# Single-head attentions of layers 0 and 3, and the maxima of layer 2, on another schedule

### What does this kernel compute?

```python
# layer 0: one head
q = query @ Wq + bq ; k = key @ Wk + bk ; v = value @ Wv + bv
scores = einsum('bqd,bkd->bqk', q, k) / sqrt(128)
scores = (scores - mean) / (std(ddof=1) + 1e-8)     # over the 1500 keys
attn = softmax(scores + where(mask, -1e-32, 0))
out = tile(attn @ v, 16) @ Wout + bout
# layer 3: one head, rows of query, key and value layer-normed
q, k, v = ln(query, ln1), ln(key, ln2), ln(value, ln3)
out = ln(softmax(q k^T / inv_scale_factor) @ v, ln4)
# layer 1: 16 heads of 64 over the context, query mask
# layer 2: causal self-attention, then 16 heads of 8 over the context
x = x + L0_xattn(layernorm(x), ctx, ctx, mask) ; x = x + L0_ffn(layernorm(x))
x = x + L1_xattn(layernorm(x), ctx, mask)      ; x = x + L1_ffn(layernorm(x))
x = x + L2_xattn(layernorm(x), ctx)            ; x = x + L2_ffn(layernorm(x))
x = x + L3_xattn(layernorm(x), ctx, ctx)       ; x = x + L3_ffn(layernorm(x))
```

### What does the change do?

- **Layer 0, preparation.** The input comes in four loads, the weights, the mask and the first four pairs of keys are issued beside it, and the preparation that does not need the normed tokens is done ahead of the layer norm. The 64 shift products become 32, with the common term added on VectorE. Queries and shifts are computed inside `paired_head`, behind the first key transposes. The output weights are loaded at the start too, and the chained steps behind the loop become two engine programs.
- **Layer 3, preparation.** The column loads and the first five pairs of keys are issued ahead of the layer norm. The weights of the second norm go into the centring matrix.
- **`paired_head`.** Scores of the next pair come ahead of the transposes of this pair's probabilities; the exponentials are three instructions, one a bank, each with its own semaphore step. In layer 3 the row scaling is GpSimd's alone, ScalarE makes the bias, and VectorE copies the transposed probabilities.
- **Layer 1** now computes the row statistics of all 32 sequences (12 `bn_stats` and 5 small steps each on VectorE, one power on GpSimd) and keeps them for layer 3.
- **Layer 2, second attention.** The slots of the maxima are moved, three of the 12 units of a sequence are done one sequence earlier, and the output's first steps come at slots 2 and 6 in place of 0 and 1. ScalarE gets one more wait.

```diff
-def paired_head(nc, c, name, ctx_dram, q_pad, o_all, mode):
...
+    def load(self, sp, n):
+        for k in range(2):
+            for p0, p1 in ((0, 112), (112, KP)):
+                sp.dma_start(self.ctx[n % self.R][p0:p1, k, :, 0:D], self.dram[2 * n + k, p0:p1]
+                             ).then_inc(self.loaded[n % self.R], 16)
+    def wait(self, eng, n):
+        eng.wait_ge(self.loaded[n % self.R], 64 * (n // self.R + 1))
+def paired_head(nc, c, name, ring, q_pad, o_all, mode):
     normed = mode["kind"] == "normed"
     P = B // 2
-    R = 5 if normed else 4
+    R, ctx = ring.R, ring.ctx
...
-                        if g == 0 and not normed:
-                            pe.wait_ge(ctx_loaded[n % R], 64 * (n // R + 1))
+                        if normed and i == 0:
+                            pe.wait_ge(rows_done, 2 * n + k + 1)
                         elif g == 0:
-                            pe.wait_ge(rows_pool, n + 1)
-                        elif g == G and normed:
-                            pe.wait_ge(rows_act, n + 1)
+                            ring.wait(pe, n)
...
-                    wait(pe, exp_done, n)
                     for i in range(3):
+                        wait(pe, exp_done, 3 * (n - 1) + i + 1 if n else 0)
                         for k in range(2):
                             m = pe.matmul(s_ps[64 * k:64 * k + 64, i * 512:i * 512 + 500], q_pad[:, 2 * n + k, :],
                                           ctxT[n % 2][:, k, i * 500:(i + 1) * 500], start=True, stop=True,
                                           skip_group_check=True, tile_position=(0, 64 * k))
-                    m.then_inc(s_done, 1)
+                        m.then_inc(s_done, 1)
-                    if g == 0:
-                        pe.wait_ge(exp_done, n + 1)
+                    pe.wait_ge(exp_done, 3 * n + g + 1)
...
-                pe.wait_ge(consts_ready, 2)
                 turned_keys(0, range(2 * G))
+                for n in range(NCH):
+                    mode["query"](pe, n, q_ps[n]).then_inc(q_made, 1)
+                mode["shifts"](pe, pt_ps[1]).then_inc(shift_made, 1)
+                pe.wait_ge(q_ready, NCH)
                 scores(0)
                 turned_keys(1, range(2 * G))
+                pe.wait_ge(shift_ready, 1)
+                pe.wait_ge(consts_ready, 1)
                 for n in range(P):
-                    turned_probs(n, 0)
-                    turned_probs(n, 1)
                     scores(n + 1)
                     if n >= 1:
                         out_turned(n - 1)
+                    turned_probs(n, 0)
+                    turned_probs(n, 1)
+                    turned_keys(n + 2, (0, 1, 2, 3))
+                    weighted(n, 0)
                     turned_probs(n, 2)
-                    turned_keys(n + 2, (0, 1))
-                    weighted(n, 0)
-                    turned_keys(n + 2, (2,))
+                    turned_keys(n + 2, (4,))
                     weighted(n, 1)
-                    turned_keys(n + 2, (3, 4, 5))
+                    turned_keys(n + 2, (5,))
                     weighted(n, 2)
                 out_turned(P - 1)
...
+                    if normed:
+                        shift = mode["shift"][:, n:n + 1]
+                        act.activation(tmp[:, 0:1], top[:, 3:4], ACT.Identity, bias=shift).then_inc(bias_step, 1)
+                        act.wait_ge(bias_step, 2 * n + 1)
+                        act.activation(bias[n % 2][:, :], tmp[:, 0:1], ACT.Identity, bias=shift, scale=-1.0
+                                       ).then_inc(bias_step, 1)
+                        act.wait_ge(bias_step, 2 * n + 2)
                     kw = {} if normed else {"scale": scale[n % 2][:, :]}
-                    act.activation(probs[n % 2][:, :].rearrange("p (i n) -> p i n", i=3), scores_of(s_ps), ACT.Exp,
-                                   bias=bias[n % 2][:, :], **kw).then_inc(exp_done, 1)
+                    for i in range(3):
+                        act.activation(probs[n % 2][:, i * 500:(i + 1) * 500], s_ps[:, i * 512:i * 512 + 500], ACT.Exp,
+                                       bias=bias[n % 2][:, :], **kw).then_inc(exp_done, 1)
...
                 def rows(n):
+                    ring.wait(pool, n)
+                    for k in range(2):
+                        part = ctx[n % R][:, k, :, 0:D]
+                        pool.tensor_tensor(part, part,
+                                           c["row_rstd"][:, (2 * n + k) * KT:(2 * n + k + 1) * KT].rearrange(
+                                               "p (t o) -> p t o", o=1).broadcast_to([KP, KT, D]),
+                                           ALU.mult).then_inc(rows_done, 1)
...
+                    if normed:
+                        dve.tensor_copy(probsT[n % 2][:, 4 * g:4 * g + 4, :],
+                                        pt_ps[u % 2][0:KP, :].rearrange("p (t q) -> p t q", t=4)).then_inc(pt_read, 1)
+                        return
...
                 for n in range(P):
-                    if not normed:
-                        turned(n, 0)
-                        turned(n, 1)
                     if n >= 1:
                         normalise(n - 1)
-                    score_stats(n + 1)
-                    if not normed:
-                        turned(n, 2)
+                    if normed:
+                        maxima(n + 1)
+                        turned(n, 0)
                     else:
-                        row_stats(n + 3)
+                        moments(n + 1)
+                        turned(n, 0)
+                        scales(n + 1)
+                    turned(n, 1)
+                    turned(n, 2)
                 normalise(P - 1)
...
+def layer0_begin(nc, c, i, w, ring, factor, q_pad, shift):
...
+                for k in ("wqT", "wkT", "bq", "bk"):
+                    sp.dma_start(w[k][:, :], i[f"L0_{k}"]).then_inc(heads_loaded, 16)
+                sp.dma_start(mask[:, :, :], i["mask_k"]).then_inc(mask_loaded, 16)
+                for n in range(ring.R):
+                    ring.load(sp, n)
+                for k in ("wvT", "wo", "bv", "bo"):
+                    sp.dma_start(w[k][:, :], i[f"L0_{k}"]).then_inc(out_loaded, 16)
...
+                pe.wait_ge(heads_loaded, 64)
+                pe.matmul(g_ps[:, 0:D], w["wqT"][:, :], w["wkT"][:, :], start=True, stop=True)
+                pe.matmul(k_ps[:, 0:1], w["wkT"][:, :], w["bq"][:, :], start=True, stop=True)
+                pe.wait_ge(wide, 1)
+                pe.matmul(b_ps[:, 0:1], w["wqT"][:, :], w["bk"][:, :], start=True, stop=True)
+                pe.matmul(b_ps[:, 1:2], w["bq_wide"][:, :], w["bk"][:, :], start=True, stop=True).then_inc(made, 1)
...
+            def _(dve):
+                dve.tensor_scalar(centre[:, :], c["centre"][:, :], col["inv"][:, :], col["w2"][:, :], ALU.mult,
+                                  ALU.mult).then_inc(scaled, 1)
+                dve.wait_ge(scaled, 1)
+        def query(pe, n, ps):
+            return pe.matmul(ps[:, 0:CH], centre[:, :], c["hT"][:, n * CH:(n + 1) * CH], start=True, stop=True)
...
                         slot(1)
+                        if first and k < 4:
+                            statistics(k // 2, k // 2, 1, range(6 * (k % 2), 6 * (k % 2) + 6))
+                        elif not last and 4 <= k < 10:
+                            statistics(2 * p + 2, 0, p + 2, range(2 * (k - 4), 2 * (k - 4) + 2))
+                        elif not last and k >= 10:
+                            statistics(2 * p + 3, 1, p + 2, range(3 * (k - 10), 3 * (k - 10) + 3))
                 for u, (kind, k) in enumerate(PROLOGUE):
                     unit(kind, k, -1, 1, u, u + 1)
...
-    MAXSLOT = (0, 2, 5, 7, 10, 12, 15, 17, 20, 22, 25, 27)
-    PLAN = [(MAXSLOT[n], "max", n, f"m{n % 2}", 1) for n in range(MAXU)]
+    MAXSLOT = (28, 31, 34, 2, 3, 7, 10, 14, 18, 20, 23, 25)
+    EARLY = 3
+    PLAN = [(MAXSLOT[n], "max", n, f"m{n % 2}", 2 if n < EARLY else 1) for n in range(MAXU)]
+    PLAN += [(1, "query", 0, "u", 2), (12, "out", 0, "u", -1), (21, "negmax", 0, "u", 1), (30, "negmax", 1, "u", 1)]
     PLAN.sort(key=lambda x: x[0])
...
                             act.wait_ge(sum_step, STEPS * b + added(t - RP))
+                        elif b > 0 and t + RP < KT - 1:
+                            act.wait_ge(sum_step, STEPS * (b - 1) + added(t + RP))
                     act.wait_ge(scores_full, HALVES * b + s + 1)
...
-                        if s == 0 and b > 0:
+                        if s == 2 and b > 0:
                             own_heads(b - 1)
-                        if s == 1 and b > 0:
+                        if s == 6 and b > 0:
                             divide(b - 1)
                         for s_, kind, k, f, n in planned(b):
```

More of the change, by code:

```diff
@@ L102, in load_constants @@
     c["hT"] = glob.sb("hT", [128, T])
[L103 to L140, removed]
     return c
@@ L867, in _ @@
             def _(sp):
[L868 to L874, removed]
```

(114 more changed lines are left out.)

341 lines of the change are left out of this document (142 added, 199 removed).

### What did one profiled run look like?

The page is one execution under the profiler, slowest core; times in us unless marked ns, Lnnn a source line. Parts: engine busy times, 40 slices in busy tenths (PEclk is TensorE's granted clock), DMA queues, the critical chain, the costliest instruction groups (busy, mean ns, idle before and its releaser), DMA issues. The chain is left out here.

```text
span 3927.4 us, 78414 instructions
## 1 busy us (share of the span) xinstructions
PE 3336.1 (85%) x30730; PEld 2389.5 (61%) x30730; DVE 2396.6 (61%) x4681; ACT 1865.8 (48%) x3454; POOL 1176.7 (30%) x738
## 2 busy tenths in 40 slices
PE   5977986999999999999996999599999993338859
PEld 4644545888778888888874777255555542225544
DVE  2435554777666666666763444588888865646635
ACT  1423333555555555555543554266666651115536
POOL 0003541111111111111103211277777760025517
PEclk7998997999999999999997999599999995558979
DMA  4640002001100010000101665333333310044300
GB/s 74 129 91 36 1 6 65 33 33 41 41 33 33 33 48 33 33 33 33 41 15 46 236 237 223 81 93 86 93 86 92 87 40 7 0 78 95 79 26 10
DMA packets 155778, 253.62 MB, mean 65 GB/s; under 512 B 11301, under 2 KB 114994, under 8 KB 155154
## 3 DMA queue, kind: packets, MB, share of 16 engines
q1 hardware_dynamic: 155410, 248.49, 22.4%
HBM read 173.82 MB, written 74.65 MB: 63 GB/s over the span
## 5 line engine op out<-in xcount | busy, mean ns | idle before, releaser
L1716 DVE TENSOR_SCALAR_CACHE_REDUCE L_p<-L_score,L_cols 128x1500 f32<-128x1500 f32 x224 | 398.7, 1780 | 382.6 <-PE L_score L1552 382.6
L1655 ACT CAST L_pthi<-L_pt 125x512 bf16<-125x512 f32 x672 | 350.8, 594 | 544.1 <-PE L_pt L1561 544.0
L1998 ACT ACTIVATE L2b_p<-L2b_score 125x448 f32<-125x448 f32 x768 | 392.0, 542 | 300.9 <-PE L2b_score L1913 293.7
L1572 PE MATMUL L_acc<-L_chi,L_pthi 125*128 125x128 bf16 x2688 | 462.0, 219 | 0.4 <-DVE L_attn L1736 0.4
L1574 PE MATMUL L_acc<-L_chi,L_ptlo 125*128 125x128 bf16 x2688 | 461.6, 219 | 0.0
L1573 PE MATMUL L_acc<-L_clo,L_pthi 125*128 125x128 bf16 x2688 | 461.5, 219 | 0.0
L1729 DVE TENSOR_TENSOR L_ptlo<-L_pt,L_pthi 125x512 bf16<-125x512 f32 x672 | 418.2, 678 | 1.1 <-ACT L_pthi L1655 1.1
L1639 ACT ACTIVATE L_p<-L_p,L_least 128x1500 f32<-128x1500 f32 x224 | 350.2, 1564 | 7.2 <-DVE L_p L1716 5.2
L1561 PEld LDWEIGHTS L_pt<-ident,L_p 128*125 128x125 f32 x2688 | 332.3, 190 | 33.4 <-issue 1.3
L1561 PE MATMUL L_pt<-ident,L_p 128*125 128x128 f32 x2688 | 334.0, 275 | 0.5 <-ACT L_p L1639 0.4
L2069 DVE TENSOR_REDUCE L2b_max<-L2b_m 112x1 f32<-112x1000 f32 x256 | 301.7, 1192 | 43.5 <-PE L2b_m L1894 43.4
(11 more groups left out here) (625 smaller groups left out, 7243.9 us busy)
## 6 DMA issues: line engine op xcount, KB each, us to landing
L2b_kst<-L_keys SPq DMA_DIRECT2D x96, 375.0 KB, 5.6
L_ctx<-dram_ctx SPq DMA_DIRECT2D x32, 750.0 KB
L_ct<-L_ct SPq DMA_DIRECT2D x32, 750.0 KB
L2a_ct<-L_ct SPq DMA_DIRECT2D x32, 750.0 KB, 14.4
L_keys<-L2a_kout SPq DMA_DIRECT2D x32, 750.0 KB, 7.7
L_values<-L2a_vout SPq DMA_DIRECT2D x32, 750.0 KB
L2b_vin<-L_values SPq DMA_DIRECT2D x32, 750.0 KB
L0x_ctx<-dram_ctx SPq DMA_DIRECT2D x32, 672.0 KB
```

The costliest lines, as they stand in the source:

```text
L1572: pe.matmul(acc, pt_hi[k % 2][:, t, :], c_hi[half][:, t, :], start=(t == 0), stop=False)
L1655: act.copy(pt_hi[k % 2][:, 4 * j:4 * j + 4, :], pt_ps[j][0:KP, :].rearrange("p (t q) -> p t q", t=4)).then_inc(hi_done, 1)
L1716: dve.tensor_scalar(probs[k % 2][:, :].rearrange("p (i n) -> p i n", i=3), score_ps[:, :].rearrange("p (i n) -> p i n", i=3)[:, :, 0:500], ...
L1998: act.activation(probs[t % RP][:, half * 2 * GW:(half + 1) * 2 * GW], score_ps[half][0:KP, 0:2 * GW], ACT.Exp).then_inc(exp_done, 1)
```

### How fast was the old version?

| | |
|---|---|
| median of 3 runs | 3923.96 us (3915.29 to 3927.44) |
| profiled execution | 3929.24 us, span 3927.4 us |
| TensorE busy | 3336.1 us (85%) |
| VectorE busy | 2396.6 us (61%) |
| ScalarE busy | 1865.8 us (48%) |
| GpSimd busy | 1176.7 us (30%) |
| mean granted TensorE clock | 0.903 |

### Did it help?

The kernel now needs 2.8% less time.

The changed kernel takes 3811.3 us (median of 4 runs, 3808.37 to 3816.38) against 3920.3 us beside it: ratio 0.9722, 95% interval 0.9701 to 0.9743. The profiled execution has a span of 3807.3 us, 120.1 us under the span before.

| stretch | before, us | after, us | won, us |
|---|---|---|---|
| start to layer 0's first key transpose | 69.8 | 48.8 | 21.0 |
| from there to layer 0's output products | 205.1 | 188.4 | 16.7 |
| from there to layer 1's first scores | 368.5 | 364.0 | 4.5 |
| layer 1, first to last scores | 1393.3 | 1406.3 | -13.0 |
| from there to layer 2's first maxima | 471.4 | 468.4 | 3.0 |

A forecast was written before the change was run, and what follows sets the result against it. It took the two single-head loops as bound by TensorE with gaps, with bare stretches around them: 3924 - 41 - 55 + 5 - 5 = 3828, and 3825 us with the clock rising sooner; range 3780 to 3868 us.

The forecast's parts named there:

- the clock's 3 us: Prologues of layers 0 and 3: the clock rises a little sooner, taking the forecast from 3828 to 3825 us.
- Layer 0, 41 us forecast: Layer 0: 25 us from the preparation, 7 from output weights loaded early, about 9 from the loop; sum 41.
- The start was to give 25: Layer 0's preparation: the idle 10 us, some 10 us of shift products and about 5 us of chained preparation go.
- their 10 us: Layer 0's preparation: halving the 64 small shift products on TensorE takes away some 10 us.
- The loop was to give 9: Layer 0's single-head loop: half of its 10% of gaps closes, about 9 of some 190 us.
- the output weights 7: Layer 0: loading the output weights early wins 7 us.
- Layer 3, 55 us forecast: Layer 3: 25 us from the preparation, 27 from the loop, 3 behind the loop; sum 55.
- the idle 20 us and some of the preparation, [...] say 25: Layer 3 before its loop: TensorE's idle 20 us and some preparation go, less first row scaling and late query step: 25.
- Layer 3's loop, 27 us forecast: Layer 3's loop: without 75.7 us of VectorE statistics, 16 pairs go from about 13.7 us to 12 each, saving 27.
- Layer 1, 5 us loss forecast: Layer 1: some 105 us of added statistics mostly hide in VectorE's 382.6 us idle before reading scores; 5 us lost.
- Layer 2, 5 us won forecast: Layer 2: TensorE is 96% busy, so replanning can close only the remaining 4%; 5 us won.
- The slower end (3945 us): Layers 1 and 2: statistics lose 0.5 us on each of 224 tiles, 112 us, and layer 2's maxima 5; slower 0.04.

### Why was the prediction right in its total, and where its terms were off?

The forecast was 3825 us (96 us won by its terms, and 3 by the clock, against 3924), in a range from 3780 to 3868 us; measured were 3811.3 us against 3920.3, 109 us won. The terms below are those of the profiled executions, which differ by 120 us; 3.0 of these lie between layers 1 and 2, where nothing was forecast, and the clock's 3 us can't be told apart from the other terms. The main cause of the outcome: two loops lost their gaps.

- Layer 3's single-head loop fell from 13.28 to 10.23 us a pair (44.2 us with its begin). TensorE had waited 2.3 us in each pair for keys that GpSimd scales, and GpSimd for VectorE's variances; after the change TensorE doesn't wait for GpSimd, and its granted clock in the loop is 1.00 in place of 0.91. With the statistics and the power put back into the loop one execution took 3942.2 us, 17.77 us a pair, but in an order that the kernel before didn't have.
- Layer 2's second attention fell from 21.79 to 20.35 us a sequence (44.2 us). TensorE had waited for VectorE's reading of the maxima twice a sequence, 0.4 us each; these waits are gone. With the slots of the maxima and the places of the output steps put back together the kernel took 3848.5 us, 21.80 us a sequence.

That the total fell into the range was partly luck: two large errors went against each other. The forecast had nothing for what the early loads cost, 55 us: with one pair of keys early the kernel took 3755.4 us, and with layer 1's new wait taken away as well 3743.2, both below the range. And layer 2 gave 34 us more than its term.

- **Layer 0, 41 us forecast: 42.2 measured, by luck of errors that cancel.** The start was to give 25 and gave 21.0: the shift products gave more than their 10 us (they ran from 32.4 to 49.7 us before, and for 1.8 us after), but SyncE's hold took 23.4 us back; with one early pair the start gives 44.4. The loop was to give 9 and gave 16.7, although it now begins with the query step, and the output weights 7 and gave 4.5. "If half of its 10% of gaps closes" was too careful: TensorE is 97% busy now. With the late scores put back the pair took 10.43 us in place of 10.21, and TensorE's wait for copied keys stayed closed, so most of the 0.88 us a pair comes with the new places of the transposes. With the old places of the key transposes and the early scores a pair took 11.32 us, by a new wait; with one exponential in place of three it took 10.22.
- **Layer 3, 55 us forecast: 48.8 measured (2.1 + 44.2 + 2.5).** The term "the idle 20 us and some of the preparation, [...] say 25" failed: 2.1 us came. The idle time was not taken away but moved ahead of the layer norm. A pair of keys is 2 x 125 x 12 x 128 x 4 bytes = 1.54 MB, five pairs are 7.7 MB, and at the 202 GB/s that the memory traffic showed meanwhile 38 us of transfer. SyncE, which must issue all of it before the block can end, was held for 36.4 us (3394 to 3430 us), and all engines with it. With only one pair early this stretch gave 33.9 us. The whole kernel then took 56 us less than the changed one, both layers together, and with none early 3771.0 us.
- **Layer 3's loop, 27 us forecast: 44.2 measured.** The forecast took 13.7 us a pair before and "layer 0's 12 us" after, both averages over a stage with its begin; the pairs themselves took 13.28 and, in layer 0, 11.09 us. The mechanism (statistics and their chain out of the loop) fits the wait that went; the size was set by the wrong pace, as both loops now run at 10.2 us with TensorE 97% busy. 24 statistics of a constant tile put on VectorE in each pair, which nobody waits for, cost 1.13 us a pair; what the chain and the new order are worth each was not separated.
- **Layer 1, 5 us loss forecast: 13.0 measured.** VectorE's idle 382.6 us did take up most of the statistics (279.7 us are left). The loss was mostly a wait that the forecast left out: GpSimd's second half of the context split stood behind the statistics in the first pair, and TensorE behind it for 8.0 us, once. With that wait moved to the loads layer 1 took 1392.9 and 1396.8 us, against 1393.3 before the change; what went beyond the 8.0 us no row names.
- **Layer 2, 5 us won forecast: 39.1 measured (44.2 in the loop less 5.1 in a longer begin).** The step that failed was that, with TensorE 96% busy, "replanning can close only the remaining 4%, and I take 5 us won". The 4% were 28 of 703 us already. And the busy share hid more: from 2600 to 2800 us TensorE ran 2145 products after the change and 2011 before, a ratio of 1.067 at the same clock of 1.00, and 21.79 us to 20.35 us a sequence is 1.071. Most of what was hidden stood in the score products: 465 of them after and 441 before filled the same 74.7 us that count as busy.
- **The slower end (3945 us) was aimed at the right places with the wrong price.** The statistics lost 13.0 us in all, and not 0.5 us on each of 224 tiles. But layer 2's slots could have done it by themselves: with only one half of that change the kernel took 3944.4 or 3928.7 us.

### What carries over to other kernels?

Loading early inside a block that ends in a barrier makes the barrier wait for the issuing engine; put only what the issuing engine can hand over by then into it (here one pair, 6.4 us), and let the rest be issued in the block that uses it. When two placements lean on each other, as maxima and output steps do here, try them together: each alone took 80 to 96 us more than neither, both together 37 us less. The same holds for undoing them: one part undone alone can make an order that neither kernel had, and its time then prices that order, not the part. A stage that shows 96% busy may still have 7% to give: compare instructions in equal windows.

### What did the runs show of the hardware that was not expected?

- **In layer 2 a short gap in each sequence went with a lower clock.** With gaps of at most 0.7 us TensorE kept a granted clock of 1.00 over 200 us; with one gap of 1.4 or 1.6 us in each sequence of 25 us windows show 0.83 to 0.91, a mix of 2.4 and 1.2 GHz. In layer 0's loop a gap of 1.2 us in each pair of 11.32 us left it at 1.00, so what else lowers it in layer 2 stays open. The Trainium skill, "TensorE: Matmul & The Clock Gate", section "HAM oscillation — how this bites in real kernels", describes such a falling back to the lower level when TensorE waits between bursts of products, with waits of 3 to 5 us for transfers as its example; this trace agrees in the falling back, with 0.83 against 1.00, and shows it beside shorter waits.
- **SyncE handed over large loads at about the pace at which their bytes moved.** The four loads of a pair (1.54 MB) took 6.39 us to issue, sixteen (6.14 MB) 29.90 us and twenty (7.68 MB) 36.38 us, which is 205 to 240 GB/s, while the memory traffic was 201 to 206 GB/s in windows of these stretches. The small loads of weights beside them took 0.28 to 0.57 us each.
- **A small VectorE operation can take seven times as long beside GpSimd.** In the changed kernel the division of 56 columns in layer 2 took from 216 to 1724 ns, with a median of 1512. One of them, with the GpSimd operation that runs beside it, and below it the last of all:

```profile
2696.41 2.08 POOL L2102 TENSOR_TENSOR L2b_psum<-L2b_psum,L2b_p 125x896 f32<-125x896 f32 x1
2697.05 1.51 DVE L2164 TENSOR_TENSOR L2b_heads<-L2b_pair,L2b_recip 128x56 f32<-128x56 f32 x1
...
3163.19 0.22 DVE L2164 TENSOR_TENSOR L2b_heads<-L2b_pair,L2b_recip 128x56 f32<-128x56 f32 x1
```

The slow one ends within 0.1 us of GpSimd's operation; at the last one GpSimd's work of the stage is over, since its last operation ended at 3160.5 us. The Trainium skill, "Advanced Engine Details and Errata", section "VectorE Performance Modes", says that VectorE's second port to SBUF is shared with GpSimd, so that operations of both can block each other; the trace agrees, but no run here took GpSimd away.
